# A transformer block on one core: TensorE's order by array shape, the FFN's second half as its own chain, idle gaps filled, and the last 512 tokens as two chunks of 256

**Profile.** One profiled execution on the slowest core, in us unless ns is written; L12 is line 12 of the kernel. 1 busy time (PEld: TensorE's weight loads), 2 busy tenths in 40 slices (PEclk: granted clock), 3 DMA queues, 4 the chain that ended last, 5 costly groups with the idle time before them and its releaser, 6 DMA issues.

```text
span 377.2 us, 10182 instructions
## 1 busy us (share of the span) xinstructions
PE 328.8 (87%) x4382; PEld 170.3 (45%) x4382; DVE 264.1 (70%) x718; ACT 298.1 (79%) x271; POOL 9.7 (3%) x34
## 2 busy tenths in 40 slices
PE   1318978999999999999998899999999999995585
PEld 1214544544445443445436344534334544764554
DVE  4799899459999235359999959111821299999885
ACT  1218879999988999999986899999999999363341
POOL 7200000000000000000000000000000000000000
PEclk9999999999999999999999999999999999999658
DMA  7100000000000000000000000000000001000100
GB/s 199 32 1 2 2 3 3 2 2 2 2 3 2 2 2 2 3 2 2 3 2 2 0 2 2 3 3 2 2 2 2 2 2 30 3 3 2 49 8 28
DMA packets 6674, 3.86 MB, mean 10 GB/s; under 512 B 1062, under 2 KB 6502, under 8 KB 6630
## 3 DMA queue, kind: packets, MB, share of 16 engines
q1 hardware_dynamic: 5766, 2.73, 2.6%
q10 hardware_dynamic: 864, 0.49, 0.4%
HBM read 2.17 MB, written 1.05 MB: 9 GB/s over the span
## 4 chain that ended last, share of the span: by engine, by line
PE 53%; DVE 39%; issue 3%; DMA 2%; SPq 1%; ACT 1%; DVEq 0%
PE o_acc L1227 26%; PE scores L1186 10%; PE scores L1352 4%; PE scores L1371 3%; DVE qs L1418 2%; PE scores L1282 2%; DVE q_tmp L1426 2%; DVE QT_global L1639 2%; DVE q_tmp L1434 2%; DVE q_tmp L1432 2%; DMA hq<-in_L_ffn_w_gate 2%; DVE o_sb L1576 1%; PE scores L1360 1%; DVE QT_local L1639 1%; DVE q_tmp L1428 1%
## 5 line engine op out<-in xcount | busy, mean ns | idle before, releaser
L1136 ACT ACTIVATE probs<-scores 128x1536 f32<-128x1536 f32 (+1 forms) x200 | 265.4, 1415 | 20.8 <-PE scores L1191 8.4
L1227 PE MATMUL o_acc<-probs,Vg 128*32 128x256 f32 (+1 forms) x2304 | 149.2, 375 | 0.8 <-DVE nu_global L1397 0.7
L1227 PEld LDWEIGHTS o_acc<-probs,Vg 128*32 128x32 f32 x2304 | 59.1, 109 | 53.1 <-issue 24.9
L1186 PE MATMUL scores<-QT_global,KT_g 32*128 32x512 f16 (+3 forms) x640 | 73.2, 356 | 3.2 <-ACT probs L1136 2.4
L1186 PEld LDWEIGHTS scores<-QT_global,KT_g 32*128 32x128 f16 x640 | 19.0, 92 | 62.1 <-issue 37.0
L1352 PE MATMUL scores<-wguT,xqT 128*128 128x352 f32 x64 | 26.9, 506 | 2.8 <-DVE KT_l L1617 1.2
L1711 DVE SCALAR_TENSOR_TENSOR h<-t_gate,scores 128x352 f32<-128x352 f32 x16 | 8.1, 509 | 20.3 <-ACT t_gate L1146 20.2
L1576 DVE STREAM_TRANSPOSE o_sb<-o_acc 128x512 f32<-128x512 f32 x16 | 11.4, 713 | 13.6 <-PE o_acc L1227 13.3
L1734 DVE TENSOR_TENSOR x_sb<-x_sb,scores 128x256 f32<-128x256 f32 x8 | 3.3, 415 | 23.7 <-PE scores L1371 23.6
L1371 PE MATMUL scores<-wdT,hqT 128*128 128x128 f32 (+1 forms) x96 | 15.5, 306 | 4.1 <-DVE nt_local L1403 4.0
L1371 PEld LDWEIGHTS scores<-wdT,hqT 128*128 128x128 f32 (+1 forms) x96 | 13.0, 208 | 7.8 <-DVE hqT L1617 4.6
(11 more groups left out here) (192 smaller groups left out, 417.8 us busy)
## 6 DMA issues: line engine op xcount, KB each, us to landing
x_sb<-in_L_attn_hidden SPq DMA_DIRECT2D x4, 256.0 KB, 4.1
out<-x_sb SPq DMA_DIRECT2D x4, 256.0 KB, 2.3
rope_sb<-rope_tables ACTq DMA_DIRECT2D x1, 256.0 KB, 3.7
hq<-in_L_ffn_w_gate SPq DMA_DIRECT2D x1, 176.0 KB
hq<-in_L_ffn_w_up SPq DMA_DIRECT2D x1, 176.0 KB
wd_raw<-in_L_ffn_w_down SPq DMA_DIRECT2D x1, 176.0 KB, 5.6
l_wq_raw<-in_L_attn_l_wq ACTq DMA_DIRECT2D x1, 64.0 KB, 3.5
g_wq_raw<-in_L_attn_g_wq SPq DMA_DIRECT2D x1, 64.0 KB, 3.2
```

Source lines behind the costliest of these rows:

```text
L1136: nc.scalar.activation(probs[:, u["slot"]:u["slot"] + nb, 0:wide], scores[:, u["bank"]:u["bank"] + nb, 0:wide], ACT.Exp, scale=EXP_SCALE). ...
L1186: mm = nc.tensor.matmul(scores[:, u["bank"] + i, p.col:p.col + size], KT["global"][rows, p.g, 0, p.k0:p.k0 + P], qt[:, p.lo:p.hi], start=j ...
L1227: mm = nc.tensor.matmul(o_acc[RQ * i:RQ * (i + 1), lo:hi], v, probs[:, plan.slot_of[RG * n + i], at:at + hi - lo], start=q.first and part ...
```

**Timings so far.**

| what | before |
|---|---|
| median of three runs | 380.2 us (379.66 to 381.94) |
| the profiled execution's own time | 379.01 us |
| its span, first to last instruction | 377.2 us |
| granted TensorE clock, mean | 0.974 |
| TensorE busy | 328.8 us (87%) |
| ScalarE busy | 298.1 us (79%) |
| VectorE busy | 264.1 us (70%) |
| exponentials, 200 instructions | 265.4 us |
| weighted sums, 2,304 matmuls | 149.2 us |
| global scores, 640 matmuls | 73.2 us |

**Computes.**

```python
x = L0_attn_hidden
xn = _layernorm(x, axis=-1)
# attention: h = xn + global(rmsnorm(xn)); h = h + local(rmsnorm(h))
x = x + _L0_attn_ref(xn, ...) + _L0_ffn_ref(xn, w_gate, w_up, w_down)

def fp4_linear(x, w):
    return jnp.einsum('bsk,nk->bsn', fp4_quant_dequant(x), fp4_quant_dequant(w))
def _L0_ffn_ref(x, w_gate, w_up, w_down):
    h = silu(fp4_linear(x, w_gate)) * fp4_linear(x, w_up)
    return fp4_linear(h, w_down)
```

**Patch.**

- The last 512 tokens become two chunks of 256; the ring goes from 18 to 16 blocks, and a unit of scores may be made when a single bank is free (before: two).
- Ranks of all kinds of work are a table (`RANK`) with new values; work in the array shape of the piece before gets 0.99 off (`SAME_MODE`). Scores get rank 0.22 when ScalarE has under 0.2 us of exponentials left, otherwise 1.28. The first part of a weighted sum gets rank 2.8 while fewer than 12 blocks wait.
- The FFN's transposes of h and its down product are a chain of their own (`downs`) behind a buffer of three quantized h (`HQ`) in place of two.
- Where the plan expects TensorE to have been idle over 0.7 us, matmuls of 512 columns on the 16-bit identity, whose result nobody reads, are put before the next piece.
- Local attention is no longer held back (`LATE_LOCAL = NC`). The FFN's line runs from 153 to 192 us in place of 90 to 280.
- A chunk's K transposes wait for the step that makes the wide keys, not for the whole of rope, and rope's steps for K come before those for Q.
- VectorE may leave a ready step for a more pressing one that will be ready soon (`PATIENCE`); several estimates of ScalarE's durations are changed.

```diff
-SIZES = (4, 4, 4, 4)
+SIZES = (4, 4, 4, 2, 2)
...
-UNIT, LEAST = 3, 2
-RING = 18
+UNIT, LEAST = 3, 1
+RING, HQ = 16, 3
 LOCAL_BUFS = 2
-LATE_LOCAL = NC - 3
+LATE_LOCAL = NC
...
+ACT_TAIL = 0.08
 MODE_SWITCH = {"qk": 0.107, "pv": 0.14, "full": 0.1}
-PATIENCE = 0
-HELP_LATE, HELP_BUSY = 0.6, 0.1
+PATIENCE = {"start": 2.2, "middle": 0.21, "tail": 0.37}
+RANK = {"turns": 0.43, "between": 0.89, "post": 2.84, "final": 0.49, "local": 2.49, "local_last": 0.35,
+        "keys_soon": 2.17, "keys": 2.74, "ffn_late": 1.76, "ffn": 2.9, "downs_held": 1.12, "downs": 2.89, "qk": 0.22,
+        "qk_early": 1.28, "pv": 1.49, "pv_single": 2.8, "pv_lag": 2.26}
+SAME_MODE, SCORES_AHEAD, PV_HOLD = 0.99, 0.2, 12
+HELP_LATE, HELP_BUSY = 0.08, 0.75
+IDLE, IDLE_END, IDLE_EACH = 0.7, 0.3, 0.22
...
-FFN_FROM, FFN_TO = 90.0, 280.0
-QK_RANK, PV_RANK = 1.0, 1.1
-BLOCK_PACE, KEYS_LEAD = 0.55, 20.0
+FFN_FROM, FFN_TO = 153.44, 191.85
+BLOCK_PACE, KEYS_LEAD = 0.91, 74.15
...
-        ffn += [("turn_h", u, 0), ("turn_h", u, 1), ("down", u)]
+    downs = [x for u in range(NT // 2) for x in (("turn_h", u, 0), ("turn_h", u, 1), ("down", u))]
...
-            return self.seen("DVE", ("rope", k, c))
+            return self.op_done.get((("rope", k, c), K_WIDE), 1e9)
...
+        elif kind == "quant_h" and op == QUANT_END and item[1] >= HQ:
+            t = max(self.seen("DVE", ("turn_h", item[1] - HQ, i)) for i in range(2))
...
-            found.append((QK_RANK, 0.0, "qk", None))
+            rank = RANK["qk" if self.scores_left(t) < SCORES_AHEAD else "qk_early"]
+            found.append((rank - SAME_MODE * (self.last_mode == "qk"), 0.0, "qk", None))
...
-                found.append((0.5 if lag > 0.6 * RING else PV_RANK, ready, "pv", None))
+                single = lag < PV_HOLD and not self.part and self.next_block < RG * len(self.quads)
+                rank = RANK["pv_lag" if lag > 0.6 * RING else "pv_single" if single else "pv"]
+                found.append((rank - SAME_MODE * (self.last_mode == "pv"), ready, "pv", None))
...
-                found.append((self.pressing(name, item, "PE"), ready, name, (item, part)))
+                found.append((self.pressing(name, item, "PE") - SAME_MODE * (self.last_mode == "full"), ready, name, (item, part)))
         if not found:
             return False
+        self.keep_busy(t)
...
+    def keep_busy(self, t):
+
+        b = min(range(BANKS), key=lambda i: self.bank_free[i])
+        since = max(self.free["PE"], CONSTS_SEEN, self.bank_free[b])
+        n = int((t - since - IDLE_END) / IDLE_EACH)
+        if t - since > IDLE and n > 0:
+            self.order["PE"].append(("idle", n, b, self.bank_user[b]))
+            self.last_mode = "full"
...
-            return 0.8 if item[-1] == NC - 1 or item[2:3] == (NC - 1,) else 1.3
+            return RANK["local_last" if item[-1] == NC - 1 or item[2:3] == (NC - 1,) else "local"]
...
-            return 0.9 if ahead * BLOCK_PACE < KEYS_LEAD else 1.5
+            return RANK["keys_soon" if ahead * BLOCK_PACE < KEYS_LEAD else "keys"]
+        if name == "downs":
+            held = self.place["ffn"]["u"] - item[1] + 1 >= HQ
+            return RANK["downs_held" if held else "downs"]
...
-        return 1.2 if late else 3.0
+        return RANK["ffn_late" if late else "ffn"]
...
-        soon = t + PATIENCE * steps(best[3])[best[4]][0]
+        left = self.coming["global"] or self.next_block < RG * len(self.quads)
+        soon = t + PATIENCE["start" if not self.units else "middle" if left else "tail"] * steps(best[3])[best[4]][0]
...
+                if what[0] == "idle":
+                    _, n, bank, user = what
...
+                    wide = ident16[:].rearrange("p (a n) -> p a n", a=1).to_broadcast([P, BANK // P, P])
+                    for _ in range(n):
+                        nc.tensor.matmul(scores[:, bank, :], ident16[:], wide, start=True, stop=True, skip_group_check=True)
+                    continue
```

More of the change, by code:

```diff
@@ L46 @@
 BANKS = 7
-UNIT, LEAST = 3, 2
-RING = 18
+UNIT, LEAST = 3, 1
+RING, HQ = 16, 3
 LOCAL_BUFS = 2
-LATE_LOCAL = NC - 3
+LATE_LOCAL = NC
 PV_COLS = 256
 PE_SEEN, ACT_SEEN, DVE_SEEN, POOL_SEEN, DMA_SEEN = 0.25, 0.2, 0.08, 0.12, 0.1
+ACT_TAIL = 0.08
 MODE_SWITCH = {"qk": 0.107, "pv": 0.14, "full": 0.1}
-PATIENCE = 0
-HELP_LATE, HELP_BUSY = 0.6, 0.1
+PATIENCE = {"start": 2.2, "middle": 0.21, "tail": 0.37}
[5 more added lines that the diff above has]
+IDLE, IDLE_END, IDLE_EACH = 0.7, 0.3, 0.22
+CONSTS_SEEN = 2.2
 F32_TURN, F16_TURN = 0.12, 0.057
-FFN_FROM, FFN_TO = 90.0, 280.0
-QK_RANK, PV_RANK = 1.0, 1.1
-BLOCK_PACE, KEYS_LEAD = 0.55, 20.0
+FFN_FROM, FFN_TO = 153.44, 191.85
+BLOCK_PACE, KEYS_LEAD = 0.91, 74.15
 X_LOADED = (4.8, 5.6, 6.3, 7.0)
@@ L193, in make_chains @@
             ffn += ffn_before(u + 1) + ffn_gates(u + 1)
-        ffn += [("turn_h", u, 0), ("turn_h", u, 1), ("down", u)]
+    downs = [x for u in range(NT // 2) for x in (("turn_h", u, 0), ("turn_h", u, 1), ("down", u))]
     roots = {k: [("root", k, c) for c in range(NC)] for k in ("global", "local")}
-    return {"key_roots": roots["global"], "value_roots": roots["local"], "turns": [], "between": between, "post": post, "local": local, "keys": keys, "ffn": ffn, "final": final}
-RSQRT = 9
+    return {"key_roots": roots["global"], "value_roots": roots["local"], "turns": [], "between": between, "post": post, "local": local, "keys": keys, "ffn": ffn, "downs": downs, "final": final}
+RSQRT, QUANT_END = 9, 9
 def f32_mm(n):
@@ L251 @@
 SQUARES, REDUCE, ADD, LAST_ROOT = 0, 2, 8, 15
-Q_NORMED, K_NORMED, K_HIGH, Q_HIGH, K_LOW, K_WIDE, Q_LOW, Q_TWICE = range(16, 24)
+K_NORMED, Q_NORMED, K_HIGH, K_LOW, K_WIDE, Q_HIGH, Q_LOW, Q_TWICE = range(16, 24)
 ROOT_AT = {5: 0, 7: 1}
@@ L262, in rope_steps @@
     made += [(small, (i - 1,)) for i in range(10, 16)]
-    return made + [(one(q), (ADD, LAST_ROOT)), (one(k), (ADD, LAST_ROOT)), (two(k), (K_NORMED,), act(k)),
-                   (two(q), (Q_NORMED,), act(q)), (one(k), (K_HIGH,)), (four(8 * 2 * k), (K_HIGH, K_LOW), act(8 * 2 * k)),
-                   (one(q), (Q_HIGH,)), (four(2 * q), (Q_HIGH, Q_LOW), act(2 * q))]
+    return made + [(one(k), (ADD, LAST_ROOT)), (one(q), (ADD, LAST_ROOT)), (two(k), (K_NORMED,), act(k)), (one(k), (K_HIGH,)),
+                   (four(8 * 2 * k), (K_HIGH, K_LOW), act(8 * 2 * k)), (two(q), (Q_NORMED,), act(q)), (one(q), (Q_HIGH,)), (four(2 * q), (Q_HIGH, Q_LOW), act(2 * q))]
 def steps(item):
@@ L328, in __init__ @@
         self.place = {name: {e: 0 for e in ("PE", "DVE")} for name in self.chains}
+        self.place["ffn"]["u"] = -1
         self.at = {}
@@ L530, in pv_time, with scores_left @@
         return sum((hi - lo) * 4 / 2400 + 0.004 for _, lo, hi in q.parts[part])
+    def scores_left(self, t):
+        waiting = sum(0.05 + u["width"] * len(u["blocks"]) / 1200 for u in self.units[len(self.exp_end):])
+        return max(self.free["ACT"] - t, 0.0) + waiting
     def mark(self, e, t, *event):
@@ L616, in pressing @@
         now = max(self.free["PE"], self.free["DVE"])
[L617 to L620, removed]
+        if name in ("turns", "between", "post", "final"):
+            return RANK[name]
         if name == "key_roots":
@@ L653, in activate @@
             self.order["ACT"].append(item)
-            end = t + 0.12 + FF / 1200
-            self.mark("ACT", end + ACT_SEEN, "ACT", item)
+            end = t + 0.05 + FF / 1200
+            self.mark("ACT", end + ACT_TAIL + ACT_SEEN, "ACT", item)
         else:
@@ L659, in activate @@
             self.order["ACT"].append(("exp", n))
-            end = t + 0.122 + u["width"] * len(u["blocks"]) / 1200
-            self.exp_end.append(end + ACT_SEEN)
+            end = t + 0.05 + u["width"] * len(u["blocks"]) / 1200
+            seen = end + ACT_TAIL + ACT_SEEN
+            self.exp_end.append(seen)
             for i in range(len(u["blocks"])):
-                self.bank_free[u["bank"] + i] = end + ACT_SEEN
-            self.times.append(end + ACT_SEEN)
+                self.bank_free[u["bank"] + i] = seen
+            self.times.append(seen)
         self.free["ACT"] = end
@@ L684, in help_step @@
         self.order["ACT"].append((item, op))
-        self.free["ACT"] = t + steps(item)[op][2]
-        self.step_made(name, item, op, self.free["ACT"] + ACT_SEEN)
+        self.free["ACT"] = t + steps(item)[op][2] - 0.11
+        self.step_made(name, item, op, t + steps(item)[op][2] + ACT_SEEN - 0.04)
         if pe_parts(item):
@@ L694, in step_made @@
         self.ffn_made += name == "ffn"
+        if item[0] == "quant_h":
+            self.place["ffn"]["u"] = item[1]
         if op + 1 < len(steps(item)):
@@ L845, in build @@
         h2 = sb("h2", [P, FF])
-        hq = sb("hq", [P, 2, 2 * FF])
+        hq = sb("hq", [P, HQ, 2 * FF])
         wgu_raw = hq[0:RPT].rearrange("p a n -> p (a n)")[:, 0:2 * FF // RPT * D].rearrange("p (a d) -> p a d", d=D)
@@ L1243, in _ @@
                     continue
+                if what[0] == "idle":
```

(20 more changed lines are left out.)

**Forecast.** TensorE was taken to set the pace over the middle, ScalarE close behind, with the loss at the ends. From 380 us, less 8 tail idle, 4 clock, 8 array shape, plus 2 fifth chunk: 362 us, 353 to 376 in 8 of 10.

**After the run.** The kernel now needs 6.2% less time.

The kernel after takes 357.41 us (median of four runs, 357.0 to 357.64), the kernel before beside it 381.07 us: a ratio of 0.938, 95% interval 0.9342 to 0.9418, 23.7 us by the medians. The profiled executions span 355.7 and 377.2 us, so their difference, 21.5 us, is what the traces can divide up.

The account below looks back on a forecast made before the run.

Parts of the forecast that it names:

- Tail idle: Last 42 us: of TensorE's 14.3 us idle, 8 us saved, as every step of the last chain has half the columns.
- The head stays: Start of the kernel, before 40 us, where TensorE idles 23.5 us: claimed unchanged, with no term in the sum.
- Staying in one array shape: TensorE's order of work: some 80 fewer shape switches at 0.1 us each, claimed to save 8 us.
- Fillers: TensorE after 350 us, where 18 us of work ran at clock 0.69: keeping the clock up saves an estimated 4 us.
- A fifth chunk's fixed instructions: On the path, from having five chunks: fixed instructions claimed to cost about 2 us.
- units of a single block: ScalarE, 94% busy: 60 extra exponential instructions of an estimated 0.14 us each, 8 us lost, in the case against the change.
- the strongest case against the change: Single-block units plus early FFN and local work starve ScalarE, eating all gain: 383 us; slower by over 1% given 0.04.
- The FFN's first half done early: Middle of the kernel: FFN work moves to where VectorE is idle, 27 of 40 us from 240 us on.

**Why the prediction was right.**

The forecast was 362 us, 353 to 376, and the time is 357.4: 23.7 us won where 18 were forecast. The direction and the range held, and the terms for idle time in the tail and for the clock were of the right size. Two steps failed, that the head stays and that the array shape brings 8 us.

**The main cause.** The kernel gained behind its last global weighted sum: from there to the end it took 56.6 us and takes 30.4 us, 26.2 us less, while that sum ends 4.7 us later. With the last 512 tokens put back into one chunk the kernel after took 371.9 us, 14.5 us more, and this stretch 50.3 us. The short last chunk and the new order need each other: the new order without the split gained 8.3 us on the kernel before, the split in the kernel before without the new order took 418.8 us in one run, 37.5 us more, and both together gain 23.7 us. With the local attention held back again the kernel after took 371.9 us too, in one run. These numbers may not be added up, since each of these edits makes the plan find a new order for everything.

In the trace the stretch has two parts. Before, TensorE first worked off left-over FFN and local matmuls, 22.55 us without a gap, and the last chunk's rope began on VectorE 23.3 us behind the last global weighted sum; after, it begins 11.4 us behind it. From there to the end it took 33.2 us and takes 19.0 us.

**Tail idle, 8 us to be saved since each step of the last chain has half the columns.** By its own measure, TensorE's idle time, this term was near: behind the last global weighted sum that idle time fell from 14.5 to 4.8 us, or to 8.4 us with the 3.7 us of fillers there counted as idle. So counted, the 26.2 us are some 6 us of idle time, some 5 us for work that no longer runs at half clock (12.5 us of it did before, at most 3.4 after), and some 15 us of TensorE's work that moved into the middle, which grew by 10.7 us. The reason given, half the columns in each step, is only a part. From the residual to the copied transpose of the last chunk it took 6.0 us and takes 2.6, from its projection to K 14.7 and 8.0, from there to its last Q transpose 6.7 and 3.2. With rope, Q transposes and K copies of the last local chunk halved in the kernel before, 5.5 us less on VectorE and ScalarE, it took about 2.8 us less. VectorE looked like the limit of that stretch, busy 48.6 of 56.6 us, and its FFN quantization wasn't: with 8.1 us of it taken off there, the kernel before took the same time, ratio 1.0 (0.9962 to 1.0038), and TensorE's 22.55 us without a gap stayed.

**"The head stays."** This step failed. The first exponential begins at 24.57 us in place of 30.58, mostly because VectorE no longer quantizes FFN weights in between the first chunk's rope steps. With 17 of those quantization steps put back the first exponential came at 29.21 us and the kernel took 361.6 us, 4.2 us more; a little of that is the clock's, which fell in the longer wait. Without the fillers it came at 26.05 us. That K's steps now come before Q's was not run alone. The diff had it: the patience of 2.2 at the start, and the FFN's line from 153 us on. I read both for the middle and the tail only.

**Staying in one array shape, 8 us.** This step failed too. The orders that the two programs make hold 434 and 406 changes of shape, 28 fewer and not 80. TensorE's useful busy time is nearly the same in both once the clock is taken out: before, 328.8 us, of which 26.0 us ran at half clock (13.45 up to 37 us, 3.77 from 347.6 to 354.5 us, 8.75 from 357.9 to 368.1 us) and would be 13.0 at full, 315.8; after, 339.0 less 23.6 of fillers, 315.4, less at most 1.7 for the 3.4 us at half clock near its end. With 46 changes fewer still, in another order, the kernel after took 376.7 us.

**Fillers, 4 us.** The size was right: without them, and with the same order, the kernel took 362.3 us, 4.9 us more. The place was wrong, and so the near hit is in part luck. I had put the 4 us behind 350 us; in the trace without fillers the last global weighted sum already ends 4.1 us later, and the stretch behind it is only 1.0 us longer.

**A fifth chunk's fixed instructions, 2 us lost, and units of a single block.** There are 219 exponentials in place of 200, for 267.1 us in place of 265.4, 1.7 us more; what the fifth chunk costs in all, no run shows alone. The 60 extra exponentials with which the strongest case against the change ended at 383 us didn't come.

**"The FFN's first half done early."** Half right: the FFN starts later (its first gated product is made at 179.5 us in place of 113.1) but is over earlier (the last step of its last quantization of h begins at 303.7 us in place of 364.8). It is compressed into the middle, where VectorE had been idle, as forecast: from 240 to 280 us VectorE is busy 38.5 us in place of 13.1.

That the total came out near is in part luck: behind the first exponential 18 us were forecast and the spans differ by 15.5, and the 6 us of the head, forecast as nothing, made up for the shape changes that brought at most some 2 us. What stays open is how the 26 us divide into shorter steps, the FFN's leaving, and the local groups' leaving: shorter steps account for a few microseconds by the run that halved a part of them, and the rest is work and waiting in fixed orders, which no run isolated. The FFN's new line and chain, the ring of 16 blocks and the other new ranks were not run alone either.

**What to carry to other kernels.**

In a kernel with a full middle, cut the trace at the last piece of the bulk work and follow the last block's chain from there station by station; its length is the price, and a busy share of 86% of one engine in that stretch is no proof that this engine sets it. Look there for an engine that has no gap at all: here it was TensorE, for 22.6 us. A shorter last block paid here only with an order that leaves little else behind the bulk work, so test both together: the order alone gained 8 us, the short block alone lost 37, and both gained 24. And look at the head for any step that isn't needed for the first piece of bulk work: a first exponential 4.6 us later made the kernel 4.2 us slower by the medians.

**What the runs showed of the hardware.**

The clock column is no witness for the start of a run. It shows 1.00 from 0 us in the kernel before, whose matmuls take about twice their later time until 37 us: 16 weighted sums take 1.94 us at 35.2 us, and 24 take 1.07 us at 37.4 us. TensorE in the kernel before, then in the kernel after, where 7 us of fillers stand in front (timelines, start and length):

```profile
8.57 1.11 PE L1270 MATMUL scores<-ident,xn 128*128 128x128 f32 x4
10.45 2.90 PE L1282 MATMUL scores<-g_wqkv,xTg 128*128 128x192 f32 x8 [0.77 <-ACT xTg L1091]
```

```profile
1.87 7.06 PE L1284 MATMUL scores<-ident 128*128 128x512 f16 x20 [1.87 <-POOL ident L1062]
...
9.78 0.66 PE L1312 MATMUL scores<-ident,xn 128*128 128x128 f32 x4
...
11.20 1.54 PE L1324 MATMUL scores<-g_wqkv,xTg 128*128 128x192 f32 x8
```

The lengths fall to near half, 1.11 to 0.66 and 2.90 to 1.54 us, which is 1.2 against 2.4 GHz. The Trainium skill, "TensorE: Matmul & The Clock Gate", Part 1, says that the default state is throttled and that activity releases it; these rows agree.

Half clock hurt less than its busy time says. Without fillers some 23 us of TensorE's work ran at half clock (12.7 us before 32.1 us, 3.4 us from 52.6 us on, 7.2 us after 349.6 us), 11.6 us more than at full clock, and the kernel lost 4.9 us.
